# A transformer block on eight cores: the second batch's input is loaded at the head of the first trip, ahead of the stacks of group 1, not behind the stacks of group 2

## The chip, the cores and the metric

The kernel runs on 8 cores of one Trainium2 chip. The 16 batches are split over the cores, two for each core, and every core has all the weights; the cores exchange nothing. The metric is the device time in microseconds (us) of the slowest core, as the median of several runs.

## The reference, cut to what matters

```python
def block(x):                                   # x: (16, 1024, 256) float32, 2 batches per core
    h = layernorm(x)
    qkv = h @ W_qkv + b_qkv                     # 16 heads of 16
    attn = einsum('bhqd,bhkd->bhqk', q, k) / 4
    attn = softmax(where(causal, attn, -inf))
    a = einsum('bhqk,bhkd->bhqd', attn, v) @ W_out + b_out
    x = x + layernorm(a)
    Wq1, Wq2 = quantize(W1), quantize(W2)       # ternary: clip(round(W / (mean|W| + eps)), -1, 1)
    f = relu(layernorm(x) @ Wq1.T + b1) @ Wq2.T + b2
    return x + layernorm(f)
```

## The kernel before

The kernel is written as one program of five engines' instruction streams, with semaphores by hand. Each core works through four segments: the **opening** (weights, the first batch's projections), the **first** trip (attention of batch 0, while the projections of batch 1 are made beside it), the **last** trip (attention of batch 1 beside the rest of batch 0) and the **closing** (the rest of batch 1). Within a segment the order of the work of TensorE (PE), ScalarE (ACT), VectorE (DVE) and GpSimd (POOL) comes from a table of numbers, which this change doesn't touch.

Attention runs in 4 groups of 4 heads, and in each group over two chunks c of 512 queries: the units (group, c) are (0,0), (0,1), (1,0), (1,1), (2,0) and so on. For a unit PE first makes scores by queries (line 1353, with the causal mask by line 1356) and DVE takes their row maxima (line 1127). The maxima are split in three bf16 parts, turned by PE (line 1363) and copied by DVE to `nmT` (line 1154). Then PE makes the scores a second time, by keys (line 1319, items `st`), with the maxima as three further rows of the contraction; ACT takes their exponential into `probs` (line 1042), and PE multiplies it with v into `acc` (line 1335, items `pv`).

The operands of both products are **stacks**: `qst[slot]` and `kst[slot]` hold bf16 parts of q and k of one group, one under the other (slot is the group's number modulo 2). They are copied there from `qc` and `kc` by 12 DMAs of 64 KB for a group and chunk, 6 for q and 6 for k (line 791, `stack_part`), and the maxima by one DMA of 12 KB (line 861, `stack_max`). All of these DMAs, and the loads of x (line 830), are issued by one engine, SyncE (SP), in program order on one hardware queue (q1 of the profile). SP waits only where the program says so: `stack_max` waits for the copy of that unit's `nmT`, `stack` for the last `st` that read the buffer.

The first product (line 1353) of a unit (g, c) waits for all 12 stacks of (g, c), the second (line 1319) for `stack_max` of (g, c):

```python
pe.wait_ge(stacked[g % 2][i // CT], ...)        # line 1353's unit: the 12 stacks
pe.wait_ge(max_stacked, ...)                    # kt == 0 and j == 0 of an st unit
```

`load_x` (line 826 and on) waits until the layer norms of the opening have read `xin` (`normed["X"]`), and issues two DMAs of 512 KB, one for each half of the 1024 rows. In the first trip `xin` is next read by DVE's `bn_stats` (line 1249), in DVE's order behind the copy of `nmT` of unit (1,1), and then by ACT's norm (line 759).

SP's program in the first trip, `work(seg)`, is a loop over the groups g: stacks of (g+1, 1), `stack_max` of (g, 1) and (g+1, 0), stacks of (g+2, 0). For g = 0 all 12 stacks of (1,1) stand ahead of `stack_max` (0,1); for g = 1 six stacks of (2,1) stand ahead of `stack_max` (1,1) and six behind it. The opening ends on SP with `stack_max` (0,0) and the 12 stacks of (1,0).

Of the kernel before, what the change touches and what calls it, by code (L numbers as in the profile page):

```python
# [349 lines left out]
def transformer_block(nc, x, w_qkv, b_qkv, w_out, b_out, w1, b1, w2, b2, out):  # L350
# [7 lines left out]
    CH = T // BANK  # L358
# [104 lines left out]
    def need(eng, semaphore, value):  # L463

        if not (isinstance(value, int) and value <= 0):
            eng.wait_ge(semaphore, value)

    def all_trips(eng, work):

        work(Segment("opening", -1))  # L470
        work(Segment("first", 0))
        work(Segment("last", NB - 1))
        work(Segment("closing", NB))

    ctx = ExitStack()
    with ctx:
# [227 lines left out]
        def qkv_part(w, part):  # L704

            if part == 2:
                return w[:, :, 2 * D:3 * D]
            return w[:, :, 0:2 * D].rearrange("p k (w h f) -> p k w h f", w=2, h=DK)[:, :, :, part, :]

        def load_bias(eng, half, loaded):  # L710

            for w in range(2):
                c = DK * w + half
                for g in range(2):
                    f = P * c + P // 2 * g
                    src = b_qkv[f:f + P // 2].rearrange("(j d) -> d j", j=GROUP)
                    eng.dma_start(bqk_col[P // 2 * g:P // 2 * (g + 1), c:c + 1], src, allow_slow_non_contiguous=True).then_inc(loaded, 16)
# [59 lines left out]
        def wait_ql(eng, seg, c, half=0):  # L777

            n = seg.done("ql", "ql", half, c, 1)
            eng.nop(nofuse=True)  # L780
            eng.wait_ge(ql_done, n)

        def stack_part(eng, slot, c, n, done):

            n, w = divmod(n, 2)
            term = PAIRS[n][w]
            rows = slice(HD * n, HD * (n + 1))
            heads = slice(HD * GROUP * slot, HD * GROUP * (slot + 1))
            cols = slice(BANK * c, BANK * (c + 1))
            dst, src = ((qst[slot][rows, c, :, :], qc), (kst[slot][rows, :, cols], kc))[w]  # L790
            eng.dma_start(dst, src[heads, term, cols]).then_inc(done, 16)  # L791
# [13 lines left out]
        @block.sync  # L805
        def _(sp):
            def load_qkv(part, loaded):

                for k in range(DK):
                    sp.dma_start(qkv_part(raw_qkv, part)[:, k], qkv_part(w_qkv.rearrange("(k p) f -> p k f", p=P), part)[:, k]).then_inc(loaded, 16)  # L810

            def load_weights():
                for part in (1, 2):
                    load_qkv(part, qkv_loaded)
                load_bias(sp, 1, qkv_loaded)
                sp.dma_start(bv_row[:, :], b_qkv[2 * D:3 * D].partition_broadcast(P)).then_inc(qkv_loaded, 16)
                sp.dma_start(raw_o, w_out.rearrange("(k p) f -> p k f", p=P)).then_inc(qkv_loaded, 16)
                sp.dma_start(bo_row[:, :], b_out.partition_broadcast(P)).then_inc(qkv_loaded, 16)
                sp.dma_start(y[:, :, :], w1.rearrange("(t p) d -> p t d", p=P)).then_inc(ffn_loaded, 16)
                for k in range(DK):  # L820
                    sp.dma_start(raw_w2[k], w2[P * k:P * (k + 1), :]).then_inc(ffn_loaded, 16)
                sp.dma_start(b1_col[:, :], b1.rearrange("(c p) -> p c", p=P), allow_slow_non_contiguous=True).then_inc(ffn_loaded, 16)
                sp.dma_start(b2_row[:, :], b2.partition_broadcast(P)).then_inc(ffn_loaded, 16)

            def load_x(seg, chunks):

                need(sp, normed["X"], seg.ia * CH)
                for c in chunks:
                    tiles = slice(CT * c, CT * (c + 1))
                    sp.dma_start(xin[:, tiles, :], x_t[seg.ia][:, tiles, :]).then_inc(x_loaded[c], 16)  # L830

            def load_residual(b):

                if b == 0:
                    sp.wait_ge(normed["X"], NB * CH)
                else:
                    sp.wait_ge(x1_ready, b * CH)
                sp.dma_start(xin[:, :, :], x_t[b]).then_inc(xres_loaded, 16)

            def stack(seg, g, c, first, end):  # L840

                slot = g % 2
                if first == 0:


                    last = ("st", g - 2, NS - 1 if c else 2 * CT - 1, GROUP - 1)
                    if g == 1:
                        need(sp, a_full, seg.base["a"])
                    elif last in seg.index["a"]:
                        sp.wait_ge(a_full, seg.done("a", *last))  # L850


                    if g in (2, 4):
                        wait_ql(sp, seg, c, (g // 2) % 2)
                for n in range(first, end):
                    stack_part(sp, slot, c, n, first_stacked[c] if (seg.name, g) == ("opening", NG) else stacked[slot][c])

            def stack_max(seg, g, c):

                sp.wait_ge(d_taken, seg.done("d_take", "nm", g, c))  # L860
                sp.dma_start(qst[g % 2][ROW_MAX:ROWS, c, :, :], nmT[:, :]).then_inc(max_stacked, 16)

            def store(b, c):

                sp.wait_ge(out_ready, b * NQ + 2 * (c + 1))
                sp.dma_start(out_t[b][:, CT * c:CT * (c + 1), :], y[:, CT * c:CT * (c + 1), :]).then_inc(out_stored, 16)

            def work(seg):
                has_a, has_b, has_c = seg.has_a, seg.has_b, seg.has_c
                if has_b:  # L870
                    if has_c:
                        load_residual(seg.ib - 1)
                    for g in range(NG):
                        if g < NG - 1 or has_a:
                            before = STACKS if g == 0 and not has_c else STACKS // 2
                            stack(seg, g + 1, 1, 0, before)
                        stack_max(seg, g, 1)
                        if g < NG - 1 or has_a:
                            stack(seg, g + 1, 1, before, STACKS)
                            stack_max(seg, g + 1, 0)  # L880
                        if g < NG - 2 or has_a:
                            stack(seg, g + 2, 0, 0, STACKS)
                        if g == 0 and has_a:
                            load_x(seg, range(CH))
                        if g == 1 and has_c:
                            load_residual(seg.ib)
                        if g >= 2 and has_c:
                            store(seg.ib - 1, g - 2)
                elif has_a:
                    load_x(seg, (0,))  # L890
                    load_qkv(0, qk_loaded)
                    load_x(seg, (1,))
                    load_weights()

                    sp.wait_ge(const_pool, N_CONST + 1)
                    stack(seg, NG, 0, 0, HW_STACKS)
                    stack(seg, NG, 1, 0, HW_STACKS_1)
                    sp.wait_ge(const_pool, N_CONST + 2)
                    stack_max(seg, NG, 0)
                    stack(seg, NG + 1, 0, 0, STACKS)  # L900
                else:
                    store(seg.ib - 1, 0)
                    for q in (2, 3):
                        sp.wait_ge(out_ready, (seg.ib - 1) * NQ + q + 1)
                        sp.dma_start(out_t[seg.ib - 1][:, 2 * q:2 * q + 2, :], y[:, 2 * q:2 * q + 2, :]).then_inc(out_stored, 16)

            all_trips(sp, work)

            sp.wait_ge(out_stored, 1 + 16 * (CH * NB + 1))
# [586 lines left out]
```

## Time and profile before

| | us |
|---|---|
| median of 3 runs | 434.71 |
| the three runs | 433.7, 434.71, 436.69 |
| the profiled execution | 436.88 |
| its span, first to last instruction of the slowest core (core 3) | 435.2 |
| spans of its eight cores | 428.2 to 435.2 |

The rows further down are of this one profiled execution. A span is shorter than the time of the same execution by what lies around it (here 1.68 us). PE is the matmul engine, PEld its weight load; `SPq` is a DMA issue on SP. PEclk is the granted clock of TensorE as a share of full speed: 1.00 is 2.4 GHz, 0.50 is 1.2 GHz. Times of rows count from the core's first instruction.

### The profile page before, as it was taken

The page shows a single profiled execution, that of the slowest core. Times are in us where ns is not written, and L with a number is a line of the kernel's source. Part 1 is how long each engine was busy: PE and PEld are TensorE (multiplying, and loading weights), DVE is VectorE, ACT ScalarE, POOL GpSimd, SP SyncE. Part 2 cuts the span into 40 slices and gives each one's busy share as a digit, 9 for nine tenths or more (in the row PEclk, how much of TensorE's full clock was granted, in tenths as well). Part 3 has the DMA queues.
Part 4 walks back from the last instruction along what each step waited for, and adds up shares of the span by engine and source line. Part 5 has one row for each costly group of instructions (what it writes and reads, how often), then busy time and mean ns, then how long its engine had stood idle before and what let it go on. Part 6 is the DMA issues. An engine that isn't in the chain of part 4 may idle for free.

```text
span 435.2 us, 10876 instructions; the slowest of 8 cores (428.2 to 435.2 us)
## 1 busy us (share of the span) xinstructions
PE 395.3 (91%) x2947; PEld 234.4 (54%) x2947; DVE 328.5 (75%) x705; ACT 269.5 (62%) x586; POOL 171.3 (39%) x260
## 2 busy tenths in 40 slices
PE   5876899997999999999999989999999998887991
PEld 5763445433346554543564436666666662276991
DVE  2678778888588877798879998878787864657663
ACT  2560057773687587686677676855665767647861
POOL 6570214476556824311205344113445136505242
PEclk9898679999599999999999999999999999999997
DMA  7941310028021102202600021013201000100011
GB/s 176 241 106 50 108 40 3 0 77 171 1 74 40 40 0 74 76 2 75 173 2 2 26 85 39 3 52 120 75 4 50 2 2 3 50 2 1 3 50 48
DMA packets 27112, 23.32 MB, mean 54 GB/s; under 512 B 5760, under 2 KB 26688, under 8 KB 27056
## 3 DMA queue, kind: packets, MB, share of 16 engines
q1 hardware_dynamic: 26704, 22.17, 18.7%
q8 instruction: 28, 0.46, 0.5%
q0 software_dynamic: 352, 0.46, 0.4%
q14 instruction: 28, 0.23, 0.2%
HBM read 7.74 MB, written 2.10 MB: 23 GB/s over the span
## 4 chain that ended last, share of the span: by engine, by line
PE 69%; DVE 9%; issue 6%; POOL 4%; SPq 4%; DMA 4%; ACT 3%; ACTq 0%; DVEq 0%; POOLq 0%
PE acc L1335 14%; PE ring_a L1319 13%; PE ring_d L1353 13%; PE ring_a L1449 6%; PE facc L1464 5%; SPq L791 4%; PE ring_d L1279 4%; PE ring_d L1411 3%; PE ring_d L1356 3%; PE facc L1353 3%; PE ring_d L1395 2%; DVE pm L1127 2%; DVE stats L1249 2%; DMA bqk_col<-L_attn_b_qkv 2%; PE ring_d L1370 2%
## 5 line engine op out<-in xcount | busy, mean ns | idle before, releaser
L1042 ACT ACTIVATE probs<-ring_a 128x512 f32<-128x512 f32 (+3 forms) x384 | 170.9, 492 | 95.4 <-PE ring_a L1319 93.2
L1127 DVE TENSOR_REDUCE pm<-ring_d 128x1 f32<-128x512 f32 (+3 forms) x256 | 158.6, 656 | 23.6 <-PE ring_d L1356 11.1
L1319 PE MATMUL ring_a<-qst,kst 99*128 99x512 bf16 (+3 forms) x384 | 121.8, 337 | 5.9 <-DMA qst<-nmT 2.9
L1353 PE MATMUL ring_d<-kst,qst 96*128 96x512 bf16 (+3 forms) x327 | 101.0, 341 | 5.4 <-DVE pm L1127 2.5
L969 POOL TENSOR_SCALAR_AFFINE_SELECT probs<-probs 128x512 f32<-128x512 f32 x64 | 42.2, 661 | 107.4 <-ACT probs L1042 107.2
L1335 PE MATMUL acc<-probs,v 128*17 128x512 f32 (+3 forms) x768 | 81.7, 499 | 0.1
L1319 PEld LDWEIGHTS ring_a<-qst,kst 99*128 99x128 bf16 x384 | 36.2, 99 | 53.1 <-issue 37.3
L1353 PEld LDWEIGHTS ring_d<-kst,qst 96*128 96x128 bf16 x327 | 32.6, 100 | 47.8 <-issue 39.3
L1356 PE MATMUL ring_d<-mask_bf,ident_bf 128*128 128x128 bf16 x222 | 44.0, 224 | 0.0
L1127 DVE TENSOR_REDUCE pm<-facc 128x1 f32<-128x512 f32 (+3 forms) x48 | 31.5, 656 | 7.5 <-PE facc L1356 4.6
L1464 PE MATMUL facc<-w2T,h_hi 128*128 128x256 f32 x128 | 30.5, 320 | 3.5 <-DVE h_lo L685 3.0
L663 ACT ACTIVATE r<-ring_a,b_col 128x256 f32<-128x256 f32 x54 | 22.5, 468 | 17.2 <-PE ring_a L1449 16.8
L980 POOL TENSOR_SCALAR var<-mv 128x2 f32<-128x2 f32 (+1 forms) x20 | 6.7, 333 | 63.1 <-DVE mv L1256 62.9
L685 DVE TENSOR_TENSOR h_lo<-r,h_hi 128x512 fp32r<-128x512 f32 x32 | 24.4, 764 | 5.9 <-ACT h_hi L677 5.9
L1335 PEld LDWEIGHTS acc<-probs,v 128*17 128x17 f32 x768 | 12.9, 95 | 24.2 <-issue 22.7
L1464 PEld LDWEIGHTS facc<-w2T,h_hi 128*128 128x128 f32 x128 | 20.6, 190 | 9.2 <-issue 7.9
L1464 PE MATMUL facc<-w2T,h_lo 128*128 128x256 f32 x128 | 25.5, 280 | 0.0
L1356 PEld LDWEIGHTS ring_d<-mask_bf,ident_bf 128*128 128x128 bf16 x222 | 22.2, 100 | 5.1 <-issue 0.6
L1249 DVE BATCH_NORM_STATS2 stats<-y 128x6 f32<-128x256 f32 x48 | 17.9, 416 | 4.8 <-POOL y L698 3.2
L1353 PE MATMUL facc<-kst,qst 96*128 96x512 bf16 (+3 forms) x57 | 19.7, 361 | 1.9 <-DMA qst<-qc 1.5
L1464 PEld LDWEIGHTS facc<-w2T,h_lo 128*128 128x128 f32 x128 | 19.7, 189 | 0.0
L983 POOL TENSOR_TENSOR rstd<-var,half_neg 128x2 f32<-128x2 f32 (+1 forms) x22 | 19.4, 881 | 0.1
(173 smaller groups left out, 621.6 us busy)
## 6 DMA issues: line engine op xcount, KB each, us to landing
qst<-qc SPq DMA_DIRECT2D x93, 64.0 KB, 2.5
kst<-kc SPq DMA_DIRECT2D x92, 64.0 KB, 2.5
xin<-x SPq DMA_DIRECT2D x4, 512.0 KB, 6.5
xin<-x SPq DMA_DIRECT2D x2, 1024.0 KB, 5.8
out<-y SPq DMA_DIRECT2D x3, 512.0 KB, 2.9
y<-L_ffn_W SPq DMA_DIRECT2D x1, 1024.0 KB, 8.4
vst<-L_attn_W_qkv SPq DMA_DIRECT2D x6, 128.0 KB, 6.0
hat_y<-L_ffn_W SPq DMA_DIRECT2D x1, 512.0 KB, 9.3
```

The lines of the kernel that those rows point to most:

```text
L663: op = nc.scalar.activation(dst, src, ACT.Relu, bias=bias)
L685: ops.tensor_tensor(h_lo[:, u % HB, :, :], r[:, u % RB, :, :], h_hi[:, u % HB, :, :].bitcast(F32), ALU.subtract).then_inc(h_lo_done, 1)
L969: nc.gpsimd.affine_select(out=diag, in_=diag, compare_op=ALU.is_ge, fill=0.0, base=0, pattern=[[0, GROUP], [1, P]], channel_multiplier=-1) ...
L1042: nc.scalar.activation(probs[seg.step(g, s) % PT][:, j, off:BANK], bank[:, off:BANK], ACT.Exp, scale=SCALE).then_inc(a_taken, 1)
L1127: nc.vector.tensor_reduce(pm[:, k0 // BANK, i, js[0]:js[-1] + 1], bank[:, 0:w * len(js)].rearrange("p (j w) -> p j w", w=w), AX_X, ALU.max ...
L1249: op = nc.vector.bn_stats(stats[:, e, i, :], src[:, t0 + i, :])
L1319: nc.tensor.matmul(bank[:, off:BANK], kst[g % 2][:, j, P * kt:P * (kt + 1)], qst[g % 2][:, c, j, off:BANK], start=True, stop=True).then_in ...
L1335: mm = nc.tensor.matmul(acc[QUAD * j:QUAD * j + HD + 1, off:BANK], v[:, kt, GROUP * (g % NG) + j, 0:HD + 1], probs[seg.step(g, s) % PT][:, ...
L1353: mm = nc.tensor.matmul(bank[:, n * w:(n + 1) * w], qst[g % 2][0:ROW_MAX, i // CT, j, P * (i % CT):P * (i % CT + 1)], kst[g % 2][0:ROW_MAX ...
L1356: mm = nc.tensor.matmul(bank[:, (n + 1) * w - P:(n + 1) * w], ident_bf[:, :], mask_bf[:, :], start=False, stop=True)
L1449: mm = nc.tensor.matmul(bank[:, QT * i:QT * (i + 1)], w1T[:, k, P * f:P * (f + 1)], a[:, k, cols], start=(n == 0 and k == 0), stop=(n == 1 ...
L1464: mm = nc.tensor.matmul(facc[:, D * t:D * (t + 1)], h[:, u % HB, i, P * t:P * (t + 1)], w2T[:, f, :], start=(f == 0 and n == 0 and t == 0) ...
```

## The change

The call of `load_x` stands at the head of the first trip's SP program; it stood at the end of the turn g = 0. `has_c` is false in the first trip alone, so the call is made there and nowhere else. The order of PE, DVE, ACT and POOL is the same.

```diff
                 if has_b:
                     if has_c:
                         load_residual(seg.ib - 1)
+                    else:
+                        load_x(seg, range(CH))
                     for g in range(NG):
...
                         if g < NG - 2 or has_a:
                             stack(seg, g + 2, 0, 0, STACKS)
-                        if g == 0 and has_a:
-                            load_x(seg, range(CH))
```

SP's program where the load stood, before: the end of the stacks of (2,0), the load, six stacks of (2,1), `stack_max` (1,1) at number 83.

```order
73 L791 DMA kst0<-kc 16x4x512
74 L830 DMA xin<-x 128x4x256 [waits normed_X]
75 L830 DMA xin<-x 128x4x256
76 L780 NO_OP [waits a_full]
77 L791 DMA qst0<-qc 16x4x512 [waits ql_done]
78 L791 DMA kst0<-kc 16x4x512
...
83 L861 DMA qst1<-nmT 3x16x128 [waits d_taken]
```

The same place now:

```order
75 L791 DMA kst0<-kc 16x4x512
76 L780 NO_OP [waits a_full]
77 L791 DMA qst0<-qc 16x4x512 [waits ql_done]
78 L791 DMA kst0<-kc 16x4x512
...
83 L861 DMA qst1<-nmT 3x16x128 [waits d_taken]
```

The two loads are gone from between the stacks of (2,0) and those of (2,1). The head of the first trip on SP, now: the last two stacks of (1,0), the load, and the first and last of the stacks of (1,1), then `stack_max` (0,1).

```order
45 L791 DMA qst1<-qc 16x4x512
46 L791 DMA kst1<-kc 16x4x512
47 L830 DMA xin<-x 128x4x256 [waits normed_X]
48 L830 DMA xin<-x 128x4x256
49 L791 DMA qst1<-qc 16x4x512
...
60 L791 DMA kst1<-kc 16x4x512
61 L861 DMA qst0<-nmT 3x16x128 [waits d_taken]
```

Before, the stacks numbered 49 to 60 here stood directly behind 46; the two loads have moved ahead of these 12 stacks, `stack_max` (0,1), `stack_max` (1,0) and the 12 stacks of (2,0).

## Rows read from the trace of the kernel before

**Rows 1.** The page's busy times, core 3 (engine, busy us, share of the span, instructions)

```profile
PE 395.3 (91%) x2947; PEld 234.4 (54%) x2947; DVE 328.5 (75%) x705; ACT 269.5 (62%) x586; POOL 171.3 (39%) x260
```

**Rows 2.** Spans and mean granted clock of the cores

```profile
core 0: 432.0 us, clock 0.965
core 1: 428.3 us, clock 0.969
...
core 3: 435.2 us, clock 0.958
...
core 7: 435.1 us, clock 0.957
```

**Rows 3.** Chain that ended last, core 3, 94 to 107 us (start us, us, what)

```profile
95.50 0.51 SPq L830
...
96.76 0.58 SPq L791
...
100.86 5.39 DMA qst<-nmT
```

**Rows 4.** PE's timeline (start, us, engine, what), core 3, then core 1

```profile
106.38 0.59 PE L1319 MATMUL ring_a<-qst,kst 99*128 99x512 bf16 x2 [2.90 <-DMA qst<-nmT]
...
101.51 0.59 PE L1319 MATMUL ring_a<-qst,kst 99*128 99x512 bf16 x2 [0.34 <-DMA qst<-nmT]
```

**Rows 5.** PE's waits for stack_max, 40 to 140 us, cores 0, 5, 7

```profile
PE ring_a L1319 <- DMA qst<-nmT: 0.7, 1, 0.7
...
PE ring_a L1319 <- DMA qst<-nmT: 2.8, 1, 2.8
...
PE ring_a L1319 <- DMA qst<-nmT: 3.8, 1, 3.8
```

**Rows 6.** PE by stretch (A:B, length, busy, PEclk, DMA share, GB/s), cores 3, 1

```profile
106.40:118.30 11.90, 11.90 (x50) 0.57 0.07 12
...
106.40:118.30 11.90, 11.52 (x79) 1.00 0.15 41
```

**Rows 7.** DVE's copies of nmT (1,1) and (3,0), cores 1, 3, 7

```profile
98.11 0.22 DVE L1154 COPY nmT<-facc 48x128 bf16<-48x128 bf16 x1
142.09 0.20 DVE L1154 COPY nmT<-ring_d 48x128 bf16<-48x128 bf16 x1
100.41 0.22 DVE L1154 COPY nmT<-facc 48x128 bf16<-48x128 bf16 x1
150.34 0.20 DVE L1154 COPY nmT<-ring_d 48x128 bf16<-48x128 bf16 x1
99.95 0.22 DVE L1154 COPY nmT<-facc 48x128 bf16<-48x128 bf16 x1
149.17 0.21 DVE L1154 COPY nmT<-ring_d 48x128 bf16<-48x128 bf16 x1
```

**Rows 8.** Landing (us, min/median/max), core 3: stacks 42 to 60, kst 95.5 to 106, xin

```profile
DMA to landing us min/median/max: 2.5/2.5/2.6
...
DMA to landing us min/median/max: 3.2/5.3/6.7
...
DMA to landing us min/median/max: 5.6/6.5/7.4
```

**Rows 9.** All engines by stretch, core 3 (last three: PEclk, DMA share, GB/s)

```profile
54.00:60.00 6.00, 5.99 (x19) 2.10 (x18) 5.34 (x11) 2.66 (x5) 0.64 (x1) 0.50 0.29 82
...
100.80:103.50 2.70, 2.65 (x22) 0.91 (x19) 2.70 (x7) 1.03 (x4) 0.62 (x2) 1.00 1.16 260
```

**Rows 10.** Core 0's wait of PE for stacks (2,0), 85 to 99 us

```profile
PE facc L1353 <- DMA kst<-kc: 1.0, 1, 1.0
```

**Rows 11.** Core 3: SP at the head of the trip; PE's first score of (1,1)

```profile
56.62 0.58 SPq L791 DMA_DIRECT2D kst<-kc  x1
...
73.71 0.38 PE L1353 MATMUL ring_d<-kst,qst 96*128 96x512 bf16 x1
```

**Rows 12.** ACT's last norm of the opening that reads xin, core 3

```profile
L759 ACT ACTIVATE att<-xin,shift,rstd x4: 587/588/603, 17.2 to 18.7; 128x256 f32<-128x256 f32 x4
```

## The prediction
> **What bounds the kernel now.** I read the page first: PE is busy for 91% of the span, DVE for 75%, the DMA queues little [rows 1]. So an idle stretch of PE that nothing makes up for later costs its own length. Second, the spans of the cores: the same program takes 428.3 us on core 1, 432.0 on core 0, 435.2 on core 3 and 435.1 on core 7, and the slow cores have the lower mean clock, 0.957 and 0.958 against 0.969 [rows 2]. The metric is the slowest core, so what counts is what cores 3 and 7 lose against core 1. Third, the chain of waits on core 3: it leaves PE, runs along SP's DMA issues, through the load of x at 95.50 us and the stacks of (2,1), and ends in one small transfer, the maxima of unit (1,1): issued at 100.86, 5.39 us long [rows 3]. Fourth, PE there: it stands still for 2.90 us on core 3, up to 106.38, so from 103.48 on, and for 0.34 us on core 1 [rows 4]; for 0.7, 2.8 and 3.8 us on cores 0, 5 and 7 [rows 5]. Fifth, the clock behind that wait: from 106.4 to 118.3 us core 3 has a granted clock of 0.57, mostly the 1.2 GHz level, and core 1 has 1.00, which is 2.4 GHz [rows 6]. Both cores are busy there, 11.90 and 11.52 us of 11.90, but core 3 issues 50 matmuls and core 1 issues 79. So the wait is paid twice on the cores that have it long.
>
> How much in all? I measure from DVE's copy of the maxima of (1,1) to that of (3,0), the same piece of program on each core [rows 7]: core 1 takes 142.09 - 98.11 = 43.98 us, core 3 150.34 - 100.41 = 49.93, core 7 149.17 - 99.95 = 49.22. Core 3 loses 5.95 us there and core 7 loses 5.24, of the 6.9 and 6.8 us by which their spans exceed core 1's.
>
> **What holds the small transfer up.** A stack lands 2.5 us after its issue where only stacks run (42 to 60 us); behind the load of x it takes 3.2 to 6.7 us, and the halves of x themselves 5.6 and 7.4 us [rows 8]. From 100.8 to 103.5 us the 16 DMA engines are fully busy (1.16) at 260 GB/s; with stacks alone they are at 0.29 [rows 9]. So a 1 MB load has been put in front of a 12 KB transfer that PE is about to need.
>
> **The change part by part.**
>
> *Removed at 95.5 us: two DMA issues on SP and 1 MB in the queue.* In issue time it is little: from 95.50 to the next stack at 96.76 [rows 3], 1.26 us. On core 3 the copy of the maxima is made at 100.41 [rows 7] and issued at 100.86; on core 1 SP was free and the same step took 0.3 us (copy 98.11, PE released 3.40 us after the copy). So the issue comes at 100.7 at best, 0.15 us earlier. What goes is the transfer. Its duration without x is not in the trace; the nearest row is the stack with 2.5 us, and a bound from above is core 1's: 3.40 us from copy to PE, less 0.3 for the issue, is 3.1 us, with some of x still under way. I take 2.5: it lands at 103.2, before PE is there at 103.48, and the wait is gone; at 3.1 it lands at 103.8 and 0.3 us stay. What is late next is what core 1 shows in the same place, since it has had nearly no wait: its 43.98 us hold everything that ACT and DVE ask for behind it. With its 0.34 us gone as well, 43.7 is the new length for all.
>
> *By core.* Core 3: 435.2 - (49.93 - 43.7) = 429.0. Core 7: 435.1 - (49.22 - 43.7) = 429.6. Core 1: 428.0. Core 0 had only 0.7 us of this wait [rows 5] and comes to 431.3. It also waited 1.0 us for the last stacks of (2,0) [rows 10], which are issued directly ahead of x and share the DMA engines with it; core 1 had none of it. Between nothing and 1.0 of it goes; I take 0.5, which gives 430.8. So core 0 becomes the slowest, and of the 6.2 us that core 3 gains the metric sees 4.4.
>
> *Added at the head of the first trip: the same two issues and the same 1 MB,* between the stacks of (1,0) and of (1,1). The load waits for the norms that read xin, and the last of them runs at 18.7 us [rows 12]: no wait. Behind it on SP are the 12 stacks of (1,1), the last of which was issued at 56.62 and is now issued at 57.9; PE first needs them at 73.71 [rows 11]. With the longest landing seen behind x, 6.7 us, they are there at 64.6, 9 us ahead of need. The transfer of the maxima of (0,1) follows later still. Cost: nothing, hidden by these 9 us, during which the DMA engines were at 0.29. If that cover were gone, each us late would be a us of PE and perhaps the clock as well (rival D). Below nothing: x is now there long before DVE reads it at about 102 us; no wait of DVE for it is in the trace, so no gain either.
>
> *A rule against this.* The rows say that a transfer issued behind x lands up to 6.7 us after its issue and not 2.5 [rows 8]. The Trainium skill, "DMA: Bandwidth & Descriptors", section on queues, rings and completion order, says why: on each DMA engine descriptors are consumed in ring order, so what SP issues behind a large load stands behind it. By this rule the move takes nothing away, it changes who stands in line; whether that is worth anything is decided by the slack of those who do, 9 us here. In "HBM Reference", section on specifications, two cores are said to share one stack's bandwidth; no row here separates that from other causes of the difference between cores 1 and 3.
>
> **The sum.** Slowest span 430.8, plus what lies around the span in this execution, 436.88 - 435.2 = 1.68, is 432.5 us: 4.4 us or 1.0% under the profiled execution. That execution is the slowest of the four known; the median of the other three is 434.71 and the best 433.7, which is what core 0's span of 432.0 and the 1.68 would give. So in ordinary runs the slowest core is often hit less than core 3 here, and against the median the forecast is a gain of 2.2 us, 0.5%. By bounds: core 0 unrelieved of anything but its 0.7 gives 433.0; nobody worse than core 7 after the change (429.6) gives 431.3. The forecast's own range is 431.2 to 433.4.
>
> **The rivals.**
>
> *A, more comes of it.* If the wait of 1.0 us on core 0 and its slow start are chance, which another execution gives to no core, all cores run like core 1: 428.3 - 0.3 + 1.7 = 429.7 us. For it: core 1 had neither in the execution shown. Against: with eight cores one of them usually draws badly.
>
> *B, the metric doesn't see it.* In ordinary runs the slowest core is one like core 0, whose clock never fell and whose wait was 0.7: 434.71 - 0.7 = 434.0. For it: the run of 433.7. Against: three of eight cores had waits of 2.8 us and more [rows 4, 5].
>
> *C, x is not the cause.* Six stacks stand right ahead of the small transfer too, and if they hold it up, PE waits as before, and the time stays at 434.7. Against it: stacks at the same pace land in 2.5 us elsewhere [rows 8].
>
> *D, slower: the collision moves.* The load pushes the stacks of (1,1) past the first score of (1,1) at 73.71. It decides only if the last of them, issued at 57.9, needs more than 15.8 us, against 6.7 seen. If it did by 3 us, the price is what core 3 paid for such a wait, 6.2 us, in place of what is saved: 432.5 + 6.2 = 438.7 us. Since all cores start this load within a short time of each other it would hit several at once.
>
> **How the numbers follow.** Forecast 0.48, A 0.21, B 0.18, C 0.08, D 0.05. A measurement of this kernel tells a change of about 1% from none, so faster by over 1% means under 430.4 (or 431 if the kernel before comes out nearer to its slow runs). A lies there, and 0.04 of the forecast: 0.25. D is slower: 0.05. The rest, 0.70, is within 1%. The range for 8 in 10 reaches from 430.0, which cuts a part of A, to 435.0, which takes in B and most of C and leaves D out.
>
> **What would show it.** In the profile of the changed kernel: x issued near 50 us on SP; the maxima of (1,1) in flight for 2.5 to 3.1 us; PE's wait for them at most 0.4 us on every core; granted clock 1.00 from 100 to 130 us on every core; 43.5 to 44.0 us between the two copies on all cores; no wait of PE for stacks near 73.7 us; spans of cores 3 and 7 no longer apart from the others. The prediction is wrong if cores still wait over 2 us in that place (C), if PE waits for the stacks of (1,1) or its clock falls near 74 us (D), or if the waits are gone and the slowest span still is above 432 (B).

## The result, and the profile after

| | before | after |
|---|---|---|
| median, us | 435.7 (4 runs) | 431.65 (4 runs) |
| profiled execution, us | 436.88 | 430.13 |
| its spans, us | 428.2 to 435.2 | 426.5 to 428.5 |

The four runs after are 430.13 (the profiled one), 431.54, 431.77 and 450.7 us. In a few executions, as in the last of these, the cores of one die or of both run at a lower clock throughout; the medians of this document include them, the ratios leave them out. The ratio is 0.9892, 95% interval 0.9852 to 0.9931: faster by 1.1%, with the interval on both sides of the 1% line. A second set of runs of the changed kernel gave 431.9 us and a ratio of 0.9896 (0.9832 to 0.996).

The spans and granted clocks of the cores after, against those of before [rows 2]; the slow pair of cores is gone:

```profile
core 0: 428.5 us, clock 0.975
core 1: 426.5 us, clock 0.975
...
core 3: 427.8 us, clock 0.969
...
core 7: 428.5 us, clock 0.965
```

What SP does on core 3 now (timeline of SP: start us, duration us, engine, line, what). First the load at the head of the trip, then the stretch at 96 us in which it stood before:

```profile
49.58 1.05 SPq L830 DMA_DIRECT2D xin<-x  x2
50.67 0.56 SPq L791 DMA_DIRECT2D qst<-qc  x1
...
57.86 0.91 SPq L791 DMA_DIRECT2D kst<-kc  x1
...
96.40 0.58 SPq L791 DMA_DIRECT2D kst<-kc  x1
98.25 0.76 SPq L861 DMA_DIRECT2D qst<-nmT  x1
```

The maxima of unit (1,1) are issued 0.29 us after their copy at 97.96, and SP had been idle for over 1 us ahead of it. What DVE copies and what PE then finds (timelines of DVE and of PE; the two copies are those of [rows 7]):

```profile
97.96 0.22 DVE L1154 COPY nmT<-facc 48x128 bf16<-48x128 bf16 x1
141.46 0.20 DVE L1154 COPY nmT<-ring_d 48x128 bf16<-48x128 bf16 x1
...
100.87 0.60 PE L1319 MATMUL ring_a<-qst,kst 99*128 99x512 bf16 x2
```

The matmul that had waited 2.90 us [rows 4] starts 2.62 us after the issue of its maxima and carries no wait: they landed in at most 2.62 us, where it had been 5.39 [rows 3]. From copy to copy it is 141.46 - 97.96 = 43.50 us, where it had been 49.93. And the clock behind it, by the windows of core 3, in the columns and the stretch of [rows 6]:

```profile
106.40:118.30 11.90, 11.90 (x84) 1.00 0.17 50
```

84 matmuls at a granted clock of 1.00 (2.4 GHz) in the time in which there were 50 at 0.57. All eight cores now need 43.5 to 43.6 us between the two copies, none waits for these maxima, and the granted clock is 1.00 from 100 to 130 us on each. What the load does at its new place, core 3, landing times of the two halves of x, and of the stacks behind it on the kst side (us, min/median/max):

```profile
DMA to landing us min/median/max: 3.6/4.8/6.1
...
DMA to landing us min/median/max: 2.7/3.7/4.7
```

The stacks of (1,1) are slower than 2.5 us there too, but the last lands at about 62.6 us (57.86 and 4.7), some 9 us ahead of PE's first need (71.58). In the page's chain that ended last, each time of the slowest core, SP's issues went from 4% of the span to 1% and PE's part from 69% to 73%:

```profile
PE 73%; DVE 9%; issue 6%; POOL 4%; ACT 3%; DMA 3%; SPq 1%; ACTq 0%; DVEq 0%; POOLq 0%
```

### The profile page after: what moved, and what is told of

Read it like the earlier page. It is cut to its first block, busy times and chain, and to the rows that moved or that the text cites. A ratio compares the mean times of both kernels' runs of the same rounds, so it can differ in the third digit from the quotient of the medians.

```text
span 428.5 us, 10876 instructions; the slowest of 8 cores (426.5 to 428.5 us)
## 1 busy us (share of the span) xinstructions
PE 390.0 (91%) x2947; PEld 232.4 (54%) x2947; DVE 326.9 (76%) x705; ACT 269.0 (63%) x586; POOL 172.2 (40%) x260
## 4 chain that ended last, share of the span: by engine, by line
PE 73%; DVE 9%; issue 6%; POOL 4%; ACT 3%; DMA 3%; SPq 1%; ACTq 0%; DVEq 0%; POOLq 0%
PE acc L1335 15%; PE ring_a L1319 14%; PE ring_d L1353 14%; PE ring_a L1449 6%; PE facc L1464 5%; PE ring_d L1279 4%; PE ring_d L1411 3%; PE ring_d L1356 3%; PE facc L1353 3%; PE ring_d L1395 2%; DVE stats L1249 2%; DMA bqk_col<-L_attn_b_qkv 2%; DVE pm L1127 2%; PE ring_d L1370 2%; POOL rstd L983 1%
## 5 line engine op out<-in xcount | busy, mean ns | idle before, releaser
L1319 PE MATMUL ring_a<-qst,kst 99*128 99x512 bf16 (+3 forms) x384 | 120.1, 331 | 3.2 <-ACT probs L1042 2.5
L1353 PE MATMUL ring_d<-kst,qst 96*128 96x512 bf16 (+3 forms) x327 | 99.3, 335 | 5.8 <-DVE pm L1127 3.0
L1356 PE MATMUL ring_d<-mask_bf,ident_bf 128*128 128x128 bf16 x222 | 43.4, 222 | 0.0
```

The lines of the kernel that those rows point to most:

```text
L1319: nc.tensor.matmul(bank[:, off:BANK], kst[g % 2][:, j, P * kt:P * (kt + 1)], qst[g % 2][:, c, j, off:BANK], start=True, stop=True).then_in ...
L1353: mm = nc.tensor.matmul(bank[:, n * w:(n + 1) * w], qst[g % 2][0:ROW_MAX, i // CT, j, P * (i % CT):P * (i % CT + 1)], kst[g % 2][0:ROW_MAX ...
L1356: mm = nc.tensor.matmul(bank[:, (n + 1) * w - P:(n + 1) * w], ident_bf[:, :], mask_bf[:, :], start=False, stop=True)
```

## The experiments

The theory, T: the transfer of x's megabyte stood in SP's queue ahead of the 12 KB of maxima of (1,1), PE waited for these, and on some cores its clock fell behind the wait. Rivals: C, the six stacks ahead of the maxima hold them up; I, it is SP's issue time; and that the early place of x matters in itself. The "length" below is the time between the copies of the maxima of (1,1) and of (3,0) on a core. The kernel before had 435.72 us (20 runs) beside the first four, 435.96 (13 runs) beside the next four, and 437.1 (11 runs) beside the last.

**The transfer taken away, its issues kept.** At the old place, in place of `load_x(seg, range(CH))`; this kernel leaves out most of the second batch's input:

```diff
-                            load_x(seg, range(CH))
+                            for c in range(CH):
+                                sp.dma_start(xin[:, CT * c, 0:16], x_t[seg.ia][:, CT * c, 0:16]).then_inc(x_loaded[c], 16)
```

> The kernel before, with x's two loads at their old place cut to 16 columns of one tile each (8 KB each in place of 512 KB); it leaves out the rest of the second batch's input, whose later values then come from old contents of xin. Two issues and the six stacks of (2,1) stay ahead of the maxima of (1,1); only the megabyte is gone. Theory T (x's transfer holds the maxima up): PE waits for the maxima at most 0.4 us on every core, 43.5 to 43.8 us between the copies of the maxima of (1,1) and (3,0), time 431.0 to 432.5, as the changed kernel. Theory C (the six stacks hold it up) or theory I (SP's issue time does): waits of up to 3 us stay on some cores and the time is 434.5 to 437, as before.

Measured: 432.19 us, ratio 0.9928 (0.9899 to 0.9957). On core 3, the two small loads, the last of the six stacks and the maxima on SP, the copies on DVE (line 1155 of this kernel) and the first matmul that needs the maxima:

```profile
92.16 1.04 SPq L885 DMA_DIRECT2D xin<-x  x2
...
96.48 0.59 SPq L791 DMA_DIRECT2D kst<-kc  x1
97.54 0.78 SPq L861 DMA_DIRECT2D qst<-nmT  x1
...
97.25 0.22 DVE L1155 COPY nmT<-facc 48x128 bf16<-48x128 bf16 x1
140.74 0.21 DVE L1155 COPY nmT<-ring_d 48x128 bf16<-48x128 bf16 x1
...
100.15 0.59 PE L1320 MATMUL ring_a<-qst,kst 99*128 99x512 bf16 x2
```

Again 0.29 us to the issue, 2.61 us to the matmul, no wait, and a length of 43.49, with both issues (1.04 us; they took 1.06 before) and all six stacks in front. No core waits for the maxima; seven have a length of 43.5. C and I fall for 1 MB. Core 5 has 45.1, outside T's 43.5 to 43.8: it waited 0.25 us for ACT and 1.8 us later 0.77 us for the stacks of (2,1), and its clock was 0.50 from 109 to 112 us. This kernel's slowest spans (432.9 on core 5, 432.1 on core 1) are not the maxima's doing: core 1 was already late at 67 us.

**Another early place.** x behind the maxima of (0,1), at 66 us, and not at the head:

```diff
                         stack_max(seg, g, 1)
+                        if g == 0 and not has_c:
+                            load_x(seg, range(CH))
```

> x is loaded behind the maxima of (0,1), at about 66 us, in the stretch in which SP and the DMA queue are idle. Theory T: no wait of over 0.4 us for the maxima of (1,1), time 431 to 432.5, the same as the changed kernel within 0.3%. A rival that the early place matters in itself (x at 50 us helps or hurts the opening's end, or its clock): the time differs from the changed kernel's 431.65 by over 1 us.

Measured: 432.1 us, ratio 0.9918 (0.989 to 0.9946); lengths of 43.4 to 43.6 on all cores, no wait for the maxima of (1,1). The changed kernel's 0.9892 and this one's 0.9918 have intervals that overlap widely. What the change brings is that x is out of the old place; the new one has no worth of its own that these runs can tell.

**Half of it.** `load_x(seg, (0,))` at the head, `load_x(seg, (1,))` at the old place.

> Half of x (512 KB) is loaded at the head of the trip, the other half at the old place. Theory T: half the bytes in front, so the wait for the maxima of (1,1) is at most 1 us on all cores and the clock does not fall behind it; time 431.5 to 433. Theory I: half of the issue time, so half of the gain: 433.5. If a fall of the clock is what costs, the gain is more than half of the 4 us, as no core waits long enough.

Measured: 431.52 us, ratio 0.9926 (0.9891 to 0.996). Only two cores wait for the maxima, 0.3 and 0.5 us; lengths of 43.4 to 44.2, and no clock fell. So 512 KB in front cost almost nothing and 1 MB up to 6.4 us of length (core 3: 49.93 against 43.5): the cost is not in proportion to the bytes. My reading, which these runs support and do not prove, is that it begins when they outlast the slack that the maxima have, and that is short: PE was there 3.07 us after the copy (103.48 - 100.41 [rows 4, 7]), and issue and landing take up to 2.9 us of it without x (0.29 and 2.62).

**Twice the bytes at the old place.** One more DMA of 1 MB, from x to the output in HBM (the output's store overwrites it later), ahead of `load_x`:

```diff
+                            load_again((1,))
                             load_x(seg, range(CH))
```

> The kernel before, with another 1 MB (a copy of x to the output in HBM, overwritten later) directly ahead of the load of x at the old place: twice the bytes in front of the maxima of (1,1). Theory T: 3 to 5 us more of wait on every core, so 3.5 to 8 us of wait, the clock falls on all eight cores, and the time is 440 to 445. Theories C and I: one or two issues more, under 1.5 us: 435 to 437.

Measured: 444.64 us, ratio 1.0208 (1.0157 to 1.0258). Waits of 5.0 to 10.0 us on the eight cores, lengths of 50.8 to 56.0, a clock under 1.00 behind the wait on every one. Core 6, PE's wait, its first matmul behind it, then the window of its PE in the columns of [rows 6], then its SP:

```profile
PE ring_a L1327 <- DMA qst<-nmT: 10.0, 1, 10.0
...
112.04 1.01 PE L1327 MATMUL ring_a<-qst,kst 99*128 99x512 bf16 x2 [10.03 <-DMA qst<-nmT]
...
106.00:118.00 12.00, 5.79 (x29) 0.57 0.46 88
...
96.87 1.80 SPq L792 DMA_DIRECT2D qst<-qc  x1
98.72 1.87 SPq L792 DMA_DIRECT2D kst<-kc  x1
...
104.88 0.80 SPq L867 DMA_DIRECT2D qst<-nmT  x1
```

The waits are larger than T had forecast at their upper end, and the last rows say why. With 2 MB in the queue, issues of stacks in a row take SP 1.0 to 1.9 us and not 0.58, so the maxima, copied at 98.93, are issued at 104.88, 5.95 us later. PE had been waiting since 102.01 (112.04 - 10.03), so 2.87 us of its 10.0 had passed before they entered the queue, and 7.16 came behind the issue. On the eight cores the issue came 1.1 to 6.0 us after the copy; with 1 MB, in both profiles of the kernel before, it had been 0.3 to 0.6. Issue time on SP, which fell as a cause for 1 MB, has its part at 2 MB.

**More at the head.** The same extra copy ahead of `load_x` at the new place, once and twice.

> The changed kernel with another 1 MB (a copy of x to the output in HBM, overwritten later) directly ahead of the load of x at the head of the trip. At the old place such a copy delayed the maxima by 3 to 9 us more. Theory T with slack: x lands at 58 to 67 us, the stacks of (1,1) and the maxima of (0,1) (issued at 65, first needed at 68) are in time or nearly so: PE's waits for them under 1 us, time 431.5 to 433. If the slack at the head is smaller than the 9 us of the prediction: waits of 1 to 4 us near 68 us and a time of 434 to 438.

> The changed kernel with 2 MB more (copies of both batches' x to the output in HBM, overwritten later) ahead of the load of x at the head of the trip: 3 MB in the queue from 50 us on. Theory T: what stands behind it is now late, first the maxima of (0,1) (issued at 65, needed at 68), then the stacks of (1,1) (needed at 73.7): PE waits 3 to 9 us for them, the clock falls behind the wait, time 437 to 444. A rival that a load at the head hurts nobody because PE is short of clock there anyway: 431.5 to 433.

Measured: with 2 MB 436.86 us, ratio 1.001 (0.9974 to 1.0047); with 3 MB 443.42 us, ratio 1.0152 (1.0079 to 1.0225). The waits are for the maxima of (0,1), not for the stacks of (1,1). Core 5 with 2 MB: the copy of these maxima, their issue and PE's matmul. Then core 4 with 3 MB: SP's issues of x and of the first stack behind it, and the same three rows:

```profile
64.68 0.22 DVE L1162 COPY nmT<-facc 48x128 bf16<-48x128 bf16 x1
67.12 0.79 SPq L867 DMA_DIRECT2D qst<-nmT  x1
71.99 0.38 PE L1327 MATMUL ring_a<-qst,kst 99*128 99x512 bf16 x1 [4.10 <-DMA qst<-nmT]
```

```profile
51.85 6.43 SPq L831 DMA_DIRECT2D xin<-x  x2
58.33 5.80 SPq L792 DMA_DIRECT2D qst<-qc  x1
...
64.20 0.22 DVE L1162 COPY nmT<-facc 48x128 bf16<-48x128 bf16 x1
...
73.45 0.80 SPq L867 DMA_DIRECT2D qst<-nmT  x1
...
77.43 0.59 PE L1327 MATMUL ring_a<-qst,kst 99*128 99x512 bf16 x1 [9.99 <-DMA qst<-nmT]
```

With 2 MB six of eight cores wait for them, 1.0 to 4.1 us, with 3 MB all eight, 2.8 to 10.0. A good part of this is again SP coming late to the issue, behind 12 stacks and not six. With 2 MB core 5's maxima are issued 2.44 us after their copy (0.3 without the extra bytes) and PE runs 4.87 us behind the issue. With 3 MB core 4's are issued 9.25 us after their copy, when 6.0 of PE's 9.99 us of wait have passed, and PE runs 3.98 us behind the issue. The better half of the expectation for 2 MB failed, its second half held. With 3 MB the time is as expected, and the waits go a little beyond the 3 to 9 us on both sides. So the head of the trip is a good place for 1 MB and not for two.

**The kernel before once more.**

> The kernel before once more, for another profile. Theory T: waits for the maxima of (1,1) that differ from core to core, 0.3 to 4 us, and 43.5 us plus the wait, plus 0.5 to 4 us where the clock falls, between the copies of (1,1) and (3,0); at least one core over 47 us.

One execution, 437.42 us. Its cores:

```profile
core 0: 428.2 us, clock 0.971
core 1: 435.9 us, clock 0.960
core 2: 435.6 us, clock 0.954
core 3: 430.8 us, clock 0.965
```

This time cores 1 and 2 are slow and core 3 isn't. The first matmuls with the maxima of (1,1), and the clock from 106.4 to 118.3 us, of cores 1, 2 and 4:

```profile
107.68 0.86 PE L1319 MATMUL ring_a<-qst,kst 99*128 99x512 bf16 x2 [4.24 <-DMA qst<-nmT]
...
105.51 1.01 PE L1319 MATMUL ring_a<-qst,kst 99*128 99x512 bf16 x2 [2.29 <-DMA qst<-nmT]
...
104.39 0.59 PE L1319 MATMUL ring_a<-qst,kst 99*128 99x512 bf16 x2 [2.14 <-DMA qst<-nmT]
...
106.40:118.30 11.90, 9.52 (x59) 0.86 0.05 11
...
106.40:118.30 11.90, 11.90 (x48) 0.50 0.02 7
...
106.40:118.30 11.90, 10.95 (x81) 1.00 0.07 24
```

The lengths are 49.3 us on core 1, 50.7 on core 2 and 45.8 on core 4. The shorter wait cost more: over 43.5 us, core 1 lost 5.8 us with 4.24 of wait, core 2 lost 7.2 with 2.29. The rest, 1.6 and 4.9 us, goes with how long the clock stayed at 1.2 GHz. Core 4 waited 2.14 us, hardly less than core 2, kept a clock of 1.00 and lost 2.3 us, the wait and no more. So the expectation held for the longest waits and missed at both ends: core 7 had no wait, core 2 lost 4.9 us beside its wait where at most 4 were expected, and core 4 lost 0.2 where at least 0.5 were.

**The changed kernel once more.**

> The changed kernel once more. 43.4 to 44 us between the copies on all eight cores, no wait for the maxima of (1,1) over 0.4 us, time 431 to 432.5, ratio to the kernel before 0.989 to 0.993.

431.9 us, as said above. No core waits for the maxima of (1,1), the clock is 1.00 from 60 to 130 us on all, and the lengths are 43.4 to 44.2; the 44.2 is core 6, which waited 1.1 us for the stacks of (2,1).

**Two more stacks ahead of the maxima.** In the changed kernel:

```diff
-                            before = STACKS if g == 0 and not has_c else STACKS // 2
+                            before = STACKS if g == 0 and not has_c else STACKS // 2 + 2 * (g == 1 and not has_c)
```

> The changed kernel with eight stacks of (2,1), not six, ahead of the maxima of (1,1): with x gone, SP is idle for about 1.3 us there (core 3: last of six issued at 96.40, the maxima at 98.25). Theory T: two more issues fit without delaying the maxima, and PE's waits for the stacks of (2,1), 0.2 to 1.1 us on most cores of the changed kernel and its variants, go; 43.3 to 43.5 us between the copies; time 431.2 to 431.9, a gain of at most 0.1% that the times can't separate. Theory C, the stacks ahead hold the maxima up: two more of them bring PE waits of 0.5 to 1.5 us for the maxima, and 432.5 to 434.

Measured: 431.64 us, ratio 0.988 (0.9849 to 0.9911). No core waits for the stacks of (2,1) any more and none for the maxima. C falls once more. The lengths stay at 43.5 to 43.7 (expected: 43.3 to 43.5) and the time at the changed kernel's 431.65: a wait removed that cost nothing measurable. None of the variants is better than the change by more than the runs can tell.

## Why the prediction was right, and where it wasn't

- *What bounds the kernel, and the wait on core 3 and 7:* right. It is the transfer (the tiny load removes the wait with all issues and stacks in place), and the two slowest cores in both profiles of the kernel before are ones that had it.
- *Maxima in flight 2.5 to 3.1 us, 2.5 taken:* at most 2.62 us; PE's wait went from 2.90 to nothing. The issue came 0.29 us after the copy, against 0.3 forecast.
- *43.7 us between the copies on all cores:* 43.5 to 43.6, on all eight.
- *Core 0 at 430.8 as the new slowest:* the term of the sum that was off. Half of its 1.0 us wait for the stacks of (2,0) was put down to x. Such waits, 0.2 to 0.7 us, stand in kernels that have no x there too: the tiny load, the load at 66 us, the changed kernel's second profile and the one with eight stacks. No run bears that part of the term out. Core 0 came out at 428.5, 2.3 us under the forecast. About half of this, 1.2 us, it had gained before its copy of the maxima of (0,1) (64.03, where it had been 65.26; its clock from 50 to 60 us was 0.66, where it had been 0.50). The clock of that stretch lies between 0.50 and 0.85 on the cores of both kernels, so I take this for a difference between executions and not for the change. Another 0.5 us is the other half of the wait for (2,0), which was gone in this execution and 0.6 us on core 0 in the second profile, where core 0 is the slowest core with 430.6. The forecast 432.5 was 0.85 us above the median of 431.65.
- *Gain of 2.2 us against the median, 0.5%:* too small, as 4.05 us came (435.7 - 431.65). Of the 1.85 us that were missed, 1.0 is the baseline (435.7 and not 434.71) and 0.85 the slowest core. The sum went from 436.88 to 432.5, a gain of 4.4, and then leaned on the three runs of before, taking the profiled one for unusual. It was not: over 20 runs the kernel before has a median of 435.72, five of them are above 436.88, and its second profile is of 437.42 us. The mechanism was right and the baseline was taken too low. With it the chances leaned the wrong way: faster by over 1% had 0.25, within 1% had 0.70, and the ratio came out at 1.1%, with an interval that leaves the two open.
- *Rival B, the slowest core is often one without the long wait:* fell, as its 434.0 us did not come; in both profiles of before the two slowest cores are ones that waited 2.3 us or more (3 and 7, then 1 and 2). It isn't so for every such core: core 5 waited 2.8 us and ended at 430.9, under core 0's 432.0. *Rival C:* fell, by the tiny load and by eight stacks. *Rival A:* the 429.7 us were not reached; two runs of the changed kernel, 430.13 and 430.74, came near.
- *Cost at the head nothing, under a cover of 9 us:* the cost was nothing, the cover was named wrongly. It was counted for the stacks of (1,1), needed at 73.7, and of the maxima of (0,1) it was only said that they follow later. These are the first to be late, as 2 and 3 MB show: issued at 65 and needed at 68, they need SP free and the queue nearly empty at about 65 us. With 2 MB the gain is all given back. *Rival D* doesn't happen at 1 MB, and its mechanism is real; its place is the (0,1) maxima.
- *The move changes who stands in line:* borne out. The stacks of (1,1) are now the slow ones (2.7 to 4.7 us on core 3, against 2.5 to 2.6 in [rows 8]), and by the runs with 2 and 3 MB it costs nothing only because of the slack at the new place. The Trainium skill, "DMA: Bandwidth & Descriptors", section on queues, rings and completion order, states that descriptors are consumed in ring order on each DMA engine, and the trace agrees with it. No run issued x from another engine, so order in SP's queue is not shown apart from a plain sharing of the DMA engines.

## What to carry to other kernels

A large load costs by what stands behind it, not by its bytes over a rate: at the old place 512 KB cost nothing that the times can tell, 1 MB 4 us and 2 MB 13 us. Ask which small transfer is issued behind the load and when that one is needed, and put the load where the next small one is far away. Look at the issues too: with 2 and 3 MB in the queue the issuing engine itself came late. On several cores look at the slowest, and at which stretch sets it apart from the fastest: the same marker read on every core shows it. A wait of PE of 2 to 4 us costs more than its length where the clock falls behind it, which here it did on most cores and not on all, so a small delay of a small transfer can be worth 1% of the kernel.

## What was not expected of the hardware

- With 2 MB queued, SP's issues of 64 KB stacks took 1.5 to 1.9 us three times in a row in place of 0.58 (core 6), and with 3 MB one took 5.80 (core 4): the issuing engine itself is held up, and with it the transfers it has still to issue. It isn't so on every core: with 2 MB at the old place, core 5's stayed between 0.57 and 0.73. Single issues of 1 to 2 us stand in all the traces, far from x too.
- The loss behind a wait follows the wait badly. Waits of 4.24 and 2.29 us in one execution were followed by 1.6 and 4.9 us of further loss; a third core of it waited 2.14 us and lost 0.2 beyond that. In the tiny-load kernel core 5 lost clock behind waits of 0.25 and 0.77 us; with the load at 66 us, two cores waited 0.8 us for the same stacks and didn't. What decides this stays open.
- Which cores have the long wait changes between executions (over 2 us on cores 3, 5 and 7, then on 1, 2 and 4), with the same program and data. What makes one core's transfer slower than another's was not tested.
